# Projecting the values of the second cross-attention once per group, then gathering and transposing them

## The chip, the cores and the metric

The kernel runs on one core of a Trainium2 chip. The metric is the device time of one execution in microseconds (us), the median of several. Before the change it is 488.48 us (three runs, 486.96 to 489.23).

The engines are named as the profile names them: PE is TensorE (its weight loads stand as PEld), DVE is VectorE, ACT is ScalarE, POOL is GpSimd, SP is SyncE, which issues the DMAs. Each runs its own program in order and waits on semaphores for the others.

## The reference, cut to what matters

The model has two gated layers on `x` (16 batches, 128 tokens, 128 features), each of them a cross-attention to the same 120 context rows per batch and then a feed-forward block:

```python
x = x + tanh(g_xattn[0]) * L0_xattn(layernorm(x), ctx)   # 16 heads of 64
x = x + tanh(g_ffn[0])   * L0_ffn(layernorm(x))          # 64 units of 16
x = x + tanh(g_xattn[1]) * L1_xattn(layernorm(x), ctx)   # 16 heads of 8, strided keys
x = x + tanh(g_ffn[1])   * L1_ffn(layernorm(x))          # two of 16 experts, and a shared part
```

The change lies in `L1_xattn`. Its heads have strides 1, 2, 4, 8, repeated: head `h` sees every `s`-th context row only.

```python
K = ctx @ Wk.T + bk;  V = ctx @ Wv.T + bv          # (B, 120, 128)
for h in range(16):                                # 8 features a head
    s = [1, 2, 4, 8][h % 4]
    scores = einsum('btd,bsd->bts', Q[:, h], K[:, h, ::s]) / sqrt(8)
    head[h] = einsum('bts,bsd->btd', softmax(scores), V[:, h, ::s])
out = stack(head) @ Wo.T + bo
```

The mixing of probabilities and values needs `V` with context rows on the partitions: all 120 rows for stride 1, and the rows that strides 2, 4 and 8 keep, put together in blocks.

## The kernel before, in words

The 16 batches are worked in four groups of four (`GB` = 4). The first layer's attention is step a, everything from its feed-forward block's sums on to the output is step b, and the norms and turns for the group after next are step n. `steps()` (L370 to L395) and `end_steps()` (L397 to L418) give one order of pieces for all engines, in which a, b and n are interleaved; each engine runs those pieces that it has a function for. `run` (L441 to L454) unrolls this order three ways: once ahead of the loop with step a of group 0 and no step b; three times as a hardware loop (`Fori`, L452) with step b of group t, step a of group t+1 and step n of group t+2; and `tail_steps()` (L423 to L437) for step b of the last group alone. So step a runs four times (once ahead of the loop, three times in it) and step b four times (three times in the loop, once in the tail).

The pieces around the change:

- `a_c3`, late in step a: PE turns the four blocks of context rows (`c3_in`) into features on partitions, in PSUM bank 3 (`c3T`, 128 x 480). ACT copies them to SBUF as `c3_f32` (L1050), then rounds them to `c3_hi` (L1052); DVE makes the rest, `c3_lo`.
- `a_gather`, next in the order: POOL gathers the rows of strides 2, 4 and 8 out of `c3_f32` into `c3_g` (L625, L627), two copies of each stride, 120 + 90 columns per batch.
- `a_s2` and `a_up2`, behind it: PE multiplies for the first feed-forward block (L1283), ACT makes its eight units' activations (L1040). Between them PE goes on with `b_down4` and `b_bc` of the group before, which end the loop's body.
- `b_v1`, in the next pass of the loop, between `a_v` and `b_turn3`: PE projects the values of each batch with three matmuls (L1331 to L1333), one each for all rows, for stride 2, and for strides 4 and 8. `c3_f32` or `c3_g` is the stationary operand, the weights `vo1[:, 0, :]` the moving one, so that rows come out on partitions. DVE copies and masks the result into `vd` (L823 to L828). The banks for the four batches are 7, 6, 5 and 7 again in the loop, and 3, 4, 0, 1 in the tail.
- `b_turn3` and `b_q1`, behind it: PE turns the normed tokens into bank 6, ACT rounds them (`xt_hi`, L1032), DVE makes `xt_lo` (L659), and PE projects the queries, which ACT copies (L1071). `b_scores` (L1346) needs the queries and the masked keys.

A bank is taken again when its last reader has counted `bankN_moved` up (`wait_free`). The order of the work is written out by hand; there is no planner.

Of the kernel before, what the change touches and what calls it, by code (L numbers as in the profile page):

```python
# [15 lines left out]
P = 128  # L16
# [5 lines left out]
def gated_layers(nc, x, ctx_rows, g_xattn, g_ffn, ln_l_w, ln_l_b, ln_c_w, ln_c_b, wq0, wkv0, wo0, bo0,  # L22
# [36 lines left out]
    with es:  # L59
# [79 lines left out]
        c3_hi, c3_lo = sb("c3_hi", [P, ROWS], F32R), sb("c3_lo", [P, ROWS], F32R)  # L139
        c3_g = sb("c3_g", [P, GB, S + 90])  # L140
        k1 = sb("k1", [P, ROWS])
# [74 lines left out]
        use("wo", 4)  # L216
        use("c3T", 3)
        use(("xT", 0), 4)
        use("s2", 4)
# [100 lines left out]
        def full_of(name, t=0):  # L320
            return full[bank_of(name, t)]
# [11 lines left out]
        for name, n in [("x_loaded", 32), ("c3_loaded", 16), ("out_stored", 16),  # L333
                        ("a_bn", 1), ("a_stats", 1), ("a_var", 1), ("a_rstd", 1), ("x_normed", 1), ("c_normed", 1),
                        ("xb_ready", 1), ("a_hi", 2), ("a_split", 2), ("p_ready", 4 * GB), ("rden_hi_ready", GB), ("rden_split", GB),
                        ("b_bn", 3), ("b_stats", 3), ("b_var", 3), ("b_rstd", 3), ("b_normed", 3), ("xbias_ready", 2),
                        ("xt_f32_ready", 1), ("xt_hi_ready", 3), ("c3_hi_ready", 1), ("c3_split", 1), ("c3_gathered", 1),
                        ("hid_ready", UNITS - 1), ("kmask_ready", 2), ("s1_done", GB), ("max_ready", GB), ("shifted", GB), ("p1_ready", GB),
                        ("sums_ready", GB), ("rsum_ready", 1),
                        ("top_ready", 1), ("top_i_ready", 1), ("dlt_ready", 1), ("ex_ready", 1), ("gate_step", 7), ("dparts_ready", 1)]:  # L340
            signal(name, n)
# [55 lines left out]
        def end_steps():  # L397
# [10 lines left out]
            for i in range(EB):  # L408
                yield ("b_down4", i)
                if i + 2 < EB:  # L410
                    yield ("b_bc", i + 2)
                if i == 0:
                    yield ("a_ln2",)
                if i == 2:
                    yield from [("a_turn2",), ("a_c3",), ("a_gather",)]
                if i == 3:
                    yield from [("a_s2",), *[("a_up2", j) for j in range(UNITS)]]
            yield from [("n_split",), ("a_late", 3), ("b_out",)]  # L418
# [101 lines left out]
        def _(pool):  # L520
# [97 lines left out]
            def a_gather(t):  # L618
                wait_moved(pool, "c3T", t)
                pool.tensor_tensor(pool_cell[:], eps[:], eps[:], ALU.add)  # L620

                src = c3_f32[:].rearrange("p (b s) -> p b s", b=GB)
                for j in range(2):
                    for i, at in [(1, 0), (2, 2 * KEYS[1])]:
                        pool.tensor_copy(c3_g[:, :, at + j * KEYS[i]:at + (j + 1) * KEYS[i]], src[:, :, ::STRIDES[i]])  # L625
                    at = 2 * (KEYS[1] + KEYS[2]) + j * KEYS[3]
                    last = pool.tensor_copy(c3_g[:, :, at:at + KEYS[3]], src[:, :, ::STRIDES[3]])  # L627
                last.then_inc(sems["c3_gathered"], 1)

# [330 lines left out]
        def _(act):  # L960
# [87 lines left out]
            def a_c3(t):  # L1048
# [3 lines left out]
                act.copy(c3_hi[:], c3_f32[:]).then_inc(sems["c3_hi_ready"], 1)  # L1052

            def b_k1(t):
                wait_full(act, "k1", t)
# [54 lines left out]
            def a_ln2(t):  # L1110
                if not (isinstance(t, int) and t == 0):
                    act.activation(table_cell[:], eps[:], ACT.Exp)

            run(act, {"a_setup": a_setup, "a_late": a_late, "n_turn": n_turn, "a_q": a_q, "a_k": a_k, "a_v": a_v, "a_scores":
                      a_scores, "a_av": a_av, "a_ln2": a_ln2, "a_turn2": a_turn2, "a_up2": a_up2, "b_g2": b_g2, "a_c3": a_c3, "b_k1": b_k1, "b_kmask": b_kmask,
                      "b_turn3": b_turn3, "b_q1": b_q1, "b_exp": b_exp, "b_probs": b_probs, "b_mix": b_mix, "b_merge_turn": b_merge_turn,
# [3 lines left out]
        def _(pe):  # L1120
# [185 lines left out]
            def a_c3(t):  # L1306
# [4 lines left out]
                last.then_inc(full_of("c3T"), 1)  # L1311

            def b_k1(t):
                wait(pe, "c3_split", t, 1)
# [11 lines left out]
            def b_v1(t, b):  # L1326
                if b == 0:
                    wait(pe, "c3_gathered", t, 1)
                wait_free(pe, ("v1", b), t)
                pv = bank(("v1", b), t)  # L1330
                pe.matmul(pv[0:S, 0:D], c3_f32[:, b * S:(b + 1) * S], vo1[:, 0, :], start=True, stop=True)  # L1331
                pe.matmul(pv[0:S, D:2 * D], c3_g[:, b, 0:S], vo1[:, 0, :], start=True, stop=True)
                pe.matmul(pv[0:90, 2 * D:3 * D], c3_g[:, b, S:], vo1[:, 0, :], start=True, stop=True).then_inc(full_of(("v1", b), t), 1)  # L1333

# [96 lines left out]
            def b_down4(t, i):  # L1431
# [7 lines left out]
                if i == EB - 1:  # L1439
# [4 lines left out]
                     a_den, "a_av": a_av, "a_spread": a_spread, "a_wo": a_wo, "a_turn2": a_turn2, "a_s2": a_s2, "b_g2": b_g2,  # L1444
                     "b_down2": b_down2, "a_c3": a_c3, "b_k1": b_k1, "b_turn3": b_turn3, "b_q1": b_q1, "b_v1": b_v1, "b_scores":
                     b_scores, "b_probs": b_probs, "b_mix": b_mix, "b_merge": b_merge, "b_merge_turn": b_merge_turn, "b_out1":
# [32 lines left out]
```

## Time and profile before

| | before |
|---|---|
| median of three runs | 488.48 us |
| the profiled execution, its span (the page gives no other time for it) | 489.4 us |
| PE busy | 416.8 us, 85% of the span |
| DVE busy | 299.0 us, 61% |
| ACT busy | 221.4 us, 45% |
| POOL busy | 84.0 us, 17% |
| mean granted clock of TensorE | 0.948 |

The times of the rows are microseconds from the first instruction. A row of the timeline has the start, the busy time, the engine, the line of the kernel, the operation with its output and inputs, shapes (partitions x elements), how many instructions the row merges, and in brackets the idle time of the engine just before and who ended it; "issue" is idle time in which the engine waited for nothing that the profile shows. A float32 matmul stands as two instructions on PE, a transpose as one. Matmuls are pipelined, so that the distance of two starts is what one costs in a full stream, and the duration of one is longer. Names of tiles are without their numbers: `c_f` is `c3_f32`, `vo` is `vo1`, `xt_lo` the rest of the turned tokens, and what lies in the large tile `hid` (`q1`, `kmask` among others) is called `hid`.

### The profile page before, as it was taken

How to read it: one execution, taken by the hardware profiler on the slowest of the kernel's cores; microseconds unless marked ns; L12 is line 12 of the kernel's file. 1: busy time of each engine (PE TensorE's matmuls, PEld its weight loads, DVE VectorE, ACT ScalarE, POOL GpSimd, SP SyncE). 2: the span in 40 equal slices, each digit the busy share in tenths (PEclk: the TensorE clock that was granted, in tenths of full speed). 3: DMA queues.
4: the chain of work that ended last, by engine and by line, in shares of the span. 5: the costliest groups of instructions: out<-in, count | busy, mean ns of one | idle time of the engine just before them, and what ended most of it. 6: DMA issues, size and time to landing. Idle time of an engine off the chain costs nothing. (4 is left out here: it accounts for less than half of the span.)

```text
span 489.4 us, 9737 instructions
## 1 busy us (share of the span) xinstructions
PE 416.8 (85%) x3563; PEld 317.9 (65%) x3563; DVE 299.0 (61%) x942; ACT 221.4 (45%) x376; POOL 84.0 (17%) x154
## 2 busy tenths in 40 slices
PE   0889997989899995998989994998999999666497
PEld 0668784667678783576769773475778876534275
DVE  4828754556987562456988563164998664494443
ACT  3456527345642563154653464244454266234240
POOL 3851005030100040040100122040100121300000
PEclk9999997998999997998999998898999999889599
DMA  6720002000000002000000003000000001000000
GB/s 179 194 69 2 3 0 62 2 2 1 1 3 0 2 21 68 1 2 1 1 1 2 1 1 88 1 1 3 1 1 2 1 0 44 0 1 0 2 0 23
DMA packets 18235, 9.66 MB, mean 20 GB/s; under 512 B 4790, under 2 KB 17926, under 8 KB 18054
## 3 DMA queue, kind: packets, MB, share of 16 engines
q1 hardware_dynamic: 18182, 8.94, 6.7%
q8 instruction: 35, 0.57, 0.5%
q14 instruction: 18, 0.15, 0.1%
HBM read 7.89 MB, written 1.05 MB: 18 GB/s over the span
## 5 line engine op out<-in xcount | busy, mean ns | idle before, releaser
L606 POOL TENSOR_TENSOR b_rs<-b_mv,eps 128x4 f32<-128x4 f32 x12 | 2.4, 201 | 247.1 <-DVE b_mv L781 247.1
L1437 PE MATMUL ps<-down_w,hid 128*128 128x128 f32 x320 | 42.4, 282 | 0.2 <-ACT hid L1104 0.2
L1437 PEld LDWEIGHTS ps<-down_w,hid 128*128 128x128 f32 x320 | 38.2, 191 | 4.9 <-issue 4.1
L1027 ACT COPY qT<-ps 128x512 f32<-128x512 f32 x32 | 18.7, 585 | 49.6 <-PE ps L1241 49.6
L845 DVE TENSOR_REDUCE mx<-ps 128x4 f32<-128x480 f32 (+1 forms) x64 | 20.6, 386 | 27.1 <-PE ps L1346 27.0
L735 DVE COPY qT<-ps 128x512 f32<-128x512 f32 x16 | 11.0, 690 | 41.1 <-PE ps L1127 41.1
L946 DVE TENSOR_TENSOR hid<-ps,hid 128x512 f32<-128x512 f32 x32 | 21.6, 685 | 20.7 <-PE ps L1429 20.7
L746 DVE TENSOR_SCALAR probs<-probs 120x512 f32<-120x512 f32 x64 | 25.3, 422 | 14.3 <-ACT probs L1021 12.4
L1021 ACT ACTIVATE probs<-ps 120x512 f32<-120x512 f32 x64 | 32.7, 597 | 1.9 <-PE ps L1214 1.9
L1262 PE MATMUL ps<-wo_s,qT 128*128 128x128 f32 x256 | 32.3, 275 | 0.0
L1262 PEld LDWEIGHTS ps<-wo_s,qT 128*128 128x128 f32 x256 | 31.4, 191 | 1.2
L1241 PEld LDWEIGHTS ps<-probs,v 120*64 120x64 f32 x512 | 27.8, 137 | 6.7 <-issue 6.7
L1214 PE MATMUL ps<-qT,kT 64*120 64x128 f32 x512 | 31.9, 274 | 0.0
L1214 PEld LDWEIGHTS ps<-qT,kT 64*120 64x120 f32 x512 | 29.3, 180 | 3.5 <-issue 3.5
L1241 PE MATMUL ps<-probs,v 120*64 120x128 f32 x512 | 31.3, 275 | 0.0
L1104 ACT ACTIVATE hid<-ps 128x512 f32<-128x512 f32 x40 | 23.9, 598 | 13.6 <-PE ps L1127 11.2
L1032 ACT CAST xt_hi<-ps 128x512 fp32r<-128x512 f32 x12 | 7.0, 586 | 47.3 <-PE ps L1130 47.3
L1230 PE MATMUL ps<-probs,den_sel 120*32 120x128 f32 x512 | 20.9, 294 | 7.4 <-DVE probs L746 7.2
L761 DVE TENSOR_TENSOR qT<-ps,qT 128x512 f32<-128x512 f32 x32 | 20.9, 683 | 7.0 <-PE ps L1252 7.0
L1230 PEld LDWEIGHTS ps<-probs,den_sel 120*32 120x32 f32 x512 | 13.6, 117 | 16.9 <-DVE probs L746 12.6
L1130 PE MATMUL ps<-ident,p 128*120 128x128 f32 x112 | 16.0, 289 | 8.8 <-ACT p L1076 8.8
L1076 ACT ACTIVATE p<-p 128x900 f32<-128x900 f32 x14 | 13.4, 955 | 18.2 <-DVE p L859 18.2
(234 smaller groups left out, 982.8 us busy)
## 6 DMA issues: line engine op xcount, KB each, us to landing
c_in<-in_ctx_dram SPq DMA_DIRECT2D x10, 240.0 KB, 3.3
x_in<-in_x_dram SPq DMA_DIRECT2D x5, 256.0 KB, 3.2
kT<-in_L_xattn_Wkv_dram SPq DMA_DIRECT2D x1, 1024.0 KB, 7.9
hid<-in_L_ffn_w_dram SPq DMA_DIRECT2D x2, 512.0 KB, 5.4
out_dram<-xs SPq DMA_DIRECT2D x4, 256.0 KB, 2.3
kT<-in_L_xattn_Wq_dram SPq DMA_DIRECT2D x1, 512.0 KB, 5.8
wo_s<-in_L_xattn_Wo_dram SPq DMA_DIRECT2D x1, 512.0 KB, 7.0
hid<-in_L_ffn_sfc_dram SPq DMA_DIRECT2D x3, 128.0 KB, 4.2
```

The source lines that it names most:

```text
L746: dve.tensor_scalar(probs[:, c], probs[:, c], EXP_LOW, EXP_HIGH, ALU.max, ALU.min).then_inc(sems["p_ready"], 1)
L761: dve.tensor_tensor(qT[:, i, :], bank(("spread", i)), qT[:, i, :], ALU.mult).then_inc(moved_of(("spread", i)), 1)
L845: last = dve.tensor_reduce(by_heads(mx[:], i), by_keys(s, i), AX.X, ALU.max)
L946: dve.tensor_tensor(hid[:, i, :], bank(("bc", i)), hid[:, i, :], ALU.mult).then_inc(moved_of(("bc", i)), 1)
L1021: act.activation(probs[:, c], bank(("s", b, c))[0:S].rearrange("p (i n) -> p i n", i=4), ACT.Exp, scale=DH ** -0.5).then_inc(moved_of(("s" ...
L1027: act.copy(qT[:, 4 * i:4 * i + 4, b * N:(b + 1) * N], bank(("av", b, i)).rearrange("p (a n) -> p a n", a=4))\
L1104: act.activation(dst, bank(("up4", i)), ACT.Silu).then_inc(moved_of(("up4", i)), 1)
L1214: last = pe.matmul(bank(("s", b, c + s))[0:S, i * N:(i + 1) * N], kT[r, pair, rows], qT[r, pair, b * N:(b + 1) * N], start=True, stop=True)
L1230: last = pe.matmul(bank(("den", b))[32 * j:32 * j + 32, b * N:(b + 1) * N], den_sel[0:S, r, :], p_of(4 * r + j), start=(r == 0), stop=(r = ...
L1241: last = pe.matmul(bank(("av", b, i))[64 * s:64 * s + 64, a * N:(a + 1) * N], v0[:, b % 2, h * DH:(h + 1) * DH], p_of(h), start=True, stop ...
L1262: last = pe.matmul(bank("wo")[:, b * D:(b + 1) * D], qT[:, i, b * N:(b + 1) * N], wo0_s[:, i, :], start=(i == 0 and b == 0), stop=(i == PA ...
L1437: last = pe.matmul(bank("down4")[:, b * D:(b + 1) * D], hid[:, i, b * N:(b + 1) * N], down_w[:, i, :], start=(i == EB and b == 0), stop=(i ...
```

## The change

The values are projected in step a, once per group, with the features on the partitions: a new piece `a_vT`. PE multiplies `vo1[:, 0, :]` (now stationary) with all 480 columns of `c3_f32`, one float32 matmul into bank 3, which `c3T` has just left; ACT copies the result to `vT` in SBUF. POOL gathers from `vT` in place of `c3_f32`, into `vT_g`. `b_v1` then holds no projection any more: it transposes the three pieces of `vT` and `vT_g` of each batch into the same banks as before, and DVE reads them as before. In the order, `a_vT` comes behind `a_s2` and ahead of `a_up2`, and `a_gather` is moved behind `a_vT`.

```diff
-        c3_g = sb("c3_g", [P, GB, S + 90])
+        vT, vT_g = sb("vT", [P, ROWS]), sb("vT_g", [P, GB, S + 90])
...
         use("c3T", 3)
+        use("vT", 3)
...
                 if i == 2:
-                    yield from [("a_turn2",), ("a_c3",), ("a_gather",)]
+                    yield from [("a_turn2",), ("a_c3",)]
                 if i == 3:
-                    yield from [("a_s2",), *[("a_up2", j) for j in range(UNITS)]]
+                    yield from [("a_s2",), ("a_vT",), ("a_gather",), *[("a_up2", j) for j in range(UNITS)]]
...
             def a_gather(t):
-                wait_moved(pool, "c3T", t)
+                wait_moved(pool, "vT", t)
...
-                src = c3_f32[:].rearrange("p (b s) -> p b s", b=GB)
+                src = vT[:].rearrange("p (b s) -> p b s", b=GB)
...
+            def a_vT(t):
+                wait_full(act, "vT", t)
+                act.copy(vT[:], bank("vT")[:, 0:ROWS]).then_inc(moved_of("vT"), 1)
...
+            def a_vT(t):
+                wait_moved(pe, "c3T", t)
+                wait_free(pe, "vT", t)
+                pe.matmul(bank("vT")[:, 0:ROWS], vo1[:, 0, :], c3_f32[:], start=True, stop=True).then_inc(full_of("vT"), 1)
...
             def b_v1(t, b):
                 if b == 0:
-                    wait(pe, "c3_gathered", t, 1)
+                    wait(pe, "v1_gathered", t, 1)
                 wait_free(pe, ("v1", b), t)
                 pv = bank(("v1", b), t)
-                pe.matmul(pv[0:S, 0:D], c3_f32[:, b * S:(b + 1) * S], vo1[:, 0, :], start=True, stop=True)
-                pe.matmul(pv[0:S, D:2 * D], c3_g[:, b, 0:S], vo1[:, 0, :], start=True, stop=True)
-                pe.matmul(pv[0:90, 2 * D:3 * D], c3_g[:, b, S:], vo1[:, 0, :], start=True, stop=True).then_inc(full_of(("v1", b), t), 1)
+                turn(pv[0:S, 0:D], vT[:, b * S:(b + 1) * S])
+                turn(pv[0:S, D:2 * D], vT_g[:, b, 0:S])
+                turn(pv[0:90, 2 * D:3 * D], vT_g[:, b, S:]).then_inc(full_of(("v1", b), t), 1)
```

## Rows read from the trace of the kernel before

**Rows 1.** The page's first part: busy time, share of the span, instructions of each engine.
```profile
PE 416.8 (85%) x3563; PEld 317.9 (65%) x3563; DVE 299.0 (61%) x942; ACT 221.4 (45%) x376; POOL 84.0 (17%) x154
```

**Rows 2.** The waits of PE: total us, times, longest us.
```profile
PE ps L1127 <- issue: 6.1, 2, 3.2
PE ps L1123 <- issue: 5.8, 2, 3.0
```

**Rows 3.** The timeline of PE where the loop jumps back the second time.
```profile
296.68 2.10 PE L1437 MATMUL ps<-down_w,hid 128*128 128x128 f32 x16
301.73 0.49 PE L1123 MATMUL ps<-lat_hi,wq_hi 128*128 128x512 f32 x1 [2.95 <-issue]
302.06 0.40 PE L1124 MATMUL ps<-lat_hi,wq_lo 128*128 128x512 f32 x1
305.63 0.79 PE L1127 MATMUL ps<-lat_lo,wq_hi 128*128 128x512 f32 x1 [3.17 <-issue]
```

**Rows 4.** The timeline around the value projections, second pass of the loop, all engines.
```profile
211.38 0.38 PE L1331 MATMUL ps<-vo,c_f 128*120 128x128 f32 x2
...
212.78 0.21 DVE L828 TENSOR_TENSOR vd<-ps,mask_b 90x64 f32<-90x64 f32 x1
...
213.17 0.21 DVE L828 TENSOR_TENSOR vd<-ps,mask_b 90x64 f32<-90x64 f32 x1
...
214.00 0.60 PE L1130 MATMUL ps<-ident,b_nrm 128*128 128x128 f32 x4
...
214.63 0.59 ACT L1032 CAST xt_hi<-ps 128x512 fp32r<-128x512 f32 x1 [2.47 <-PE ps L1130]
...
216.07 0.49 PE L1123 MATMUL ps<-xt_hi,qk_hi 128*128 128x512 f32 x1 [0.16 <-DVE xt_lo L659]
...
218.03 1.02 PE L1346 MATMUL ps<-hid 64*128 64x450 f32 x4 [0.32 <-ACT hid L1071]
```

**Rows 5.** The timeline around the turned context, second pass of the loop, all engines.
```profile
292.13 0.57 ACT L1050 COPY c_f<-ps 128x480 f32<-128x480 f32 x1
...
293.98 1.05 PE L1437 MATMUL ps<-down_w,hid 128*128 128x128 f32 x8
...
294.18 4.12 ACT L1040 ACTIVATE hid<-ps,up_c,fcol 128x512 f32<-128x512 f32 x6 [0.85 <-PE ps L1127]
...
295.20 1.27 POOL L602 TENSOR_TENSOR xb<-x_in,bo_b 128x512 f32<-128x512 f32 x1
...
298.16 1.47 ACT L1040 ACTIVATE hid_more<-ps,up_c,fcol 128x512 f32<-128x512 f32 x2
...
306.46 0.59 ACT L1006 COPY qT<-ps 128x512 f32<-128x512 f32 x1 [6.83 <-PE ps L1127]
```

**Rows 6.** The timeline of PE: a stream of transposes, and wide float32 matmuls.
```profile
335.56 1.09 PE L1130 MATMUL ps<-ident,p 128*120 128x128 f32 x8 [1.95 <-ACT p L1076]
...
427.30 1.78 PE L1346 MATMUL ps<-hid 64*128 64x450 f32 x8 [0.82 <-ACT hid L1071]
```

**Rows 7.** The timeline of the tail: the last value projections and the queries.
```profile
423.30 0.64 PE L1331 MATMUL ps<-vo,c_f 128*120 128x128 f32 x2
...
424.17 0.69 DVE L659 TENSOR_TENSOR xt_lo<-ps,xt_hi 128x512 fp32r<-128x512 f32 x1 [1.83 <-ACT xt_hi L1032]
...
425.53 0.48 PE L1123 MATMUL ps<-xt_hi,qk_hi 128*128 128x512 f32 x1
```

**Rows 8.** The timeline of PE ahead of the loop, behind the first feed-forward matmul.
```profile
79.57 0.63 PE L1123 MATMUL ps<-lat_hi,wq_hi 128*128 128x512 f32 x1
...
80.00 0.63 PE L1124 MATMUL ps<-lat_hi,wq_lo 128*128 128x512 f32 x1
```

**Rows 9.** Stretches: length, busy us (instructions) by engine, granted clock, DMA share, GB/s.
```profile
303.00:309.00 6.00, 3.37 (x8) 1.45 (x8) 0.00 (x0) 1.17 (x2) 0.00 (x0) 0.50 0.23 59
310.00:336.00 26.00, 23.47 (x141) 16.26 (x140) 13.18 (x46) 9.97 (x18) 4.92 (x9) 1.00 0.01 2
```

**Rows 10.** The page's third part: DMA queue, kind: packets, MB, share of 16 engines.
```profile
q8 instruction: 35, 0.57, 0.5%
```

More of the change, by code:

```diff
@@ L336, in gated_layers @@
                         ("b_bn", 3), ("b_stats", 3), ("b_var", 3), ("b_rstd", 3), ("b_normed", 3), ("xbias_ready", 2),
-                        ("xt_f32_ready", 1), ("xt_hi_ready", 3), ("c3_hi_ready", 1), ("c3_split", 1), ("c3_gathered", 1),
+                        ("xt_f32_ready", 1), ("xt_hi_ready", 3), ("c3_hi_ready", 1), ("c3_split", 1), ("v1_gathered", 1),
                         ("hid_ready", UNITS - 1), ("kmask_ready", 2), ("s1_done", GB), ("max_ready", GB), ("shifted", GB), ("p1_ready", GB),
@@ L618, in a_gather @@
             def a_gather(t):
-                wait_moved(pool, "c3T", t)
+                wait_moved(pool, "vT", t)
                 pool.tensor_tensor(pool_cell[:], eps[:], eps[:], ALU.add)
-                src = c3_f32[:].rearrange("p (b s) -> p b s", b=GB)
+                src = vT[:].rearrange("p (b s) -> p b s", b=GB)
                 for j in range(2):
                     for i, at in [(1, 0), (2, 2 * KEYS[1])]:
-                        pool.tensor_copy(c3_g[:, :, at + j * KEYS[i]:at + (j + 1) * KEYS[i]], src[:, :, ::STRIDES[i]])
+                        pool.tensor_copy(vT_g[:, :, at + j * KEYS[i]:at + (j + 1) * KEYS[i]], src[:, :, ::STRIDES[i]])
                     at = 2 * (KEYS[1] + KEYS[2]) + j * KEYS[3]
-                    last = pool.tensor_copy(c3_g[:, :, at:at + KEYS[3]], src[:, :, ::STRIDES[3]])
-                last.then_inc(sems["c3_gathered"], 1)
+                    last = pool.tensor_copy(vT_g[:, :, at:at + KEYS[3]], src[:, :, ::STRIDES[3]])
+                last.then_inc(sems["v1_gathered"], 1)
             def b_k1(t):
@@ L1114, in _ @@
             run(act, {"a_setup": a_setup, "a_late": a_late, "n_turn": n_turn, "a_q": a_q, "a_k": a_k, "a_v": a_v, "a_scores":
-                      a_scores, "a_av": a_av, "a_ln2": a_ln2, "a_turn2": a_turn2, "a_up2": a_up2, "b_g2": b_g2, "a_c3": a_c3, "b_k1": b_k1, "b_kmask": b_kmask,
+                      a_scores, "a_av": a_av, "a_ln2": a_ln2, "a_turn2": a_turn2, "a_up2": a_up2, "b_g2": b_g2, "a_c3": a_c3, "a_vT": a_vT, "b_k1": b_k1, "b_kmask": b_kmask,
                       "b_turn3": b_turn3, "b_q1": b_q1, "b_exp": b_exp, "b_probs": b_probs, "b_mix": b_mix, "b_merge_turn": b_merge_turn,
@@ L1444, in _ @@
                      a_den, "a_av": a_av, "a_spread": a_spread, "a_wo": a_wo, "a_turn2": a_turn2, "a_s2": a_s2, "b_g2": b_g2,
-                     "b_down2": b_down2, "a_c3": a_c3, "b_k1": b_k1, "b_turn3": b_turn3, "b_q1": b_q1, "b_v1": b_v1, "b_scores":
+                     "b_down2": b_down2, "a_c3": a_c3, "a_vT": a_vT, "b_k1": b_k1, "b_turn3": b_turn3, "b_q1": b_q1, "b_v1": b_v1, "b_scores":
                      b_scores, "b_probs": b_probs, "b_mix": b_mix, "b_merge": b_merge, "b_merge_turn": b_merge_turn, "b_out1":
```

## The prediction

> **What bounds the kernel now.** The page's first part says where to look: PE is busy 416.8 of 489.4 us, no other engine over 61% [rows 1]. So the first question of each edit is whether PE's own order gets longer or shorter there, and whether PE is the one that the others wait for at that place. The chain of waits accounts for a small share of the span only; I go by PE's waits and by the timeline. Of PE's waits the largest that comes back in the loop names no engine at all: "issue", twice at L1123 and twice at L1127, 11.9 us in all [rows 2]. The timeline places it. The loop's last product ends at 298.8; the first product of the next pass starts 2.95 us later, the second follows, and then PE stands still again for 3.17 us [rows 3]. At the first jump back the same two instructions wait (the count of two in rows 2). On the two ways without a jump, into the loop and out of it, neither wait occurs. PE runs without its instructions there, and this matters below. Then the timeline of the two stretches that the change edits: the value projections [rows 4] and the turned context [rows 5].
>
> **What the value stretch gets back.** Twelve float32 matmuls of 128 columns run from 211.38 to 214.00, where the turn of the normed tokens begins [rows 4]: 2.62 us, 0.218 each, as two instructions 0.109 apart. A transpose of the same shape is one instruction: eight of them are done in 1.09 us, and without the last one's own duration (0.27) the seven distances come to 0.117 each [rows 6]. Twelve transposes cost 1.40 us, so PE needs 1.22 us less in each of the four groups.
>
> In the loop not all of that is on the path. The fourth batch uses the first one's bank again, and the turn behind it the second one's. DVE releases the first at 212.99 (212.78 + 0.21) and the second at 213.38 [rows 4], and these times do not hang on PE: DVE is busy with the norm ahead of them and runs into them without idle time. So the three transposes of the fourth batch start at about 213.05, end their issue at 213.40, and the turn starts at 213.43 where it started at 214.00: 0.57 us. From there each step waits for the one before: ACT's rounding right after the turn (214.63, after 2.47 us idle), the queries on PE, which waited for DVE's `xt_lo` (216.07), and the scores, which waited for ACT's copy (218.03) [rows 4]. All of them move by 0.57. Bounds: 0, if DVE's masking were the limit all through, and 1.22. I take 0.57; three passes give 1.7 us.
>
> In the tail the first two batches are projected while PE would wait anyway. The other two start at 423.30 at the low clock, and the queries follow at 425.53, although `xt_lo` is there at 424.86 [rows 7]. Six transposes at half the clock (2 x 0.117 each) end 1.2 us earlier than the matmuls, so the queries can start at 424.9: 0.6 us at most, and at least 0. I take 0.45, since part of the queries' products then runs at the low clock. Gains together: 2.15 us.
>
> **What the new projection costs.** One float32 matmul of 480 columns, two instructions. At 0.109 us per 128 columns [rows 4] that is 0.41 each, 0.82 together. The lower bound is 0.45, from the 450-column instructions of rows 6 (1.78 us for eight, two at a time in different halves of the array, which this one can't do); the upper is 1.64, the same at the low clock. I take 0.82, the row of the same operands. In the loop it goes in ahead of the product at 293.98, which starts without idle time [rows 5], and PE goes on without a gap to the end of the body. So it is paid in full in three passes. Ahead of the loop PE also has no gap behind that place, and its distance there is 0.43 [rows 8], the low clock; I take 0.85 for it, as the low clock ends at some later time all the same. Four projections: 3.3 us. PE's wait for `c3_f32` costs nothing: the copy ends at 292.70, 1.3 us ahead of that place [rows 5]; without this cover all of PE's remaining body would wait with it.
>
> ACT's new copy costs 0.57 (that of `c3_f32`) and, being ahead of the eight activations, makes them wait for the projection: they start at about 295.5 in place of 294.18 and end 1.35 us later than now, at 301.0 [rows 5]. Behind them ACT waits 6.83 us, until PE has left the jump [rows 5], so that is hidden; the copies of the next pass, which stand behind it in ACT's queue, have that room. POOL's gather (from the copy's end at 292.70 to 295.20, when its next piece starts [rows 5]) moves by 3 us, and with it the sum `xb`, for which SP's next load of `x` waits. That load stands behind the store of the output in SP's queue, and the store waits for PE's end of the body; nothing is late. The gathered values are read behind the jump, which takes over 6 us alone [rows 3]. In the tail, where there is no jump, a whole feed-forward block lies between; were that too short, the tail would pay up to those 3 us.
>
> **What the jump makes of it.** Between the two stalls lie just two weight loads and two matmuls with the register work for their waits [rows 3]. At both jumps the second stall is at the same instruction, so I read it as a fixed place in PE's program: the end of a block of instructions whose successor is fetched only when the block is entered. The change lengthens PE's program ahead of the loop by five instructions: two weight loads, two matmuls, and one for the second of the two waits. The loop's head then lies five instructions nearer to that place. I count six between head and stall (the four of the rows and two for registers). So the two stalls meet, and the two matmuls come out behind the second. Their price is two distances of the low clock, 0.43 each [rows 8], since the granted clock behind a jump is 0.50, 1.2 GHz, and 1.00 later [rows 9]. Per jump 0.86 at most; 0 if the place doesn't move; below that the rival that follows. I take 0.7, as part of the work only moves out of the slow stretch: 1.4 us for two jumps.
>
> The rule that bears on it, in the Trainium skill, "Runtime: NRT & Kernel Launch", section "Instruction fetch mechanics": instructions come in blocks of 16 KiB (256 instructions), and a taken branch to a block outside the window has to fetch it first. The trace agrees in two things, the stalls at jumps alone and a queue named "instruction" with 0.57 MB in 35 packets [rows 10], 16 KB each. By that rule the sum changes with the place of a block's edge, and one more instruction would take a whole stall out.
>
> **The sum.** +3.3 for four projections, -1.7 and -0.45 for the values, +1.4 for the jumps: +2.55 us. The profiled execution, 489.4, would become 491.9. Its span is 0.9 above the median of the runs, 488.48, which would become 491.0.
>
> **Rivals.**
> - The loop's head crosses the edge (faster). If five instructions are enough to bring the head into the next block, the second stall goes at both jumps: 6.1 us less [rows 2], and the 1.4 aren't paid. 2.55 - 1.4 - 6.1 = -4.95: 483.5. For it: the margin is one instruction by my count. Against: four instructions are seen between head and stall, so that it must be five or fewer. It decides from a sixth instruction on, or from one register instruction fewer than I count. Chance 0.10.
> - The values give back all of it, the jumps cost nothing. 3.3 - 3 x 1.22 - 0.6 = -0.96: 487.5. For it: PE is the busy engine. Against: the banks' release times by DVE. Chance 0.16, together with mixed cases that end below 489.
> - DVE hides the gain: the three loop gains are 0. 3.3 + 1.4 - 0.45 = 4.25: 492.7. For it: DVE's two releases are 0.39 apart [rows 4], and three transposes take 0.35, so that DVE is the slower of the two from there on. Against: the turn on PE needs only the second batch's bank. Chance 0.12.
> - The clock answers to the lighter stretch. In the tail the clock had risen when the queries began (0.48 against 0.64 [rows 7]), behind matmuls that are now half as many instructions. If it stays low through the queries and the first scores, the eight score matmuls take twice their 1.78 us [rows 6] and the queries' three 0.2 more each: +2.4, 493.4. Against: transposes are instructions of the same length. Chance 0.12.
>
> **How the numbers follow.** My forecast, +2.55 with its own range of 489.6 to 492.4, has 0.50. About 0.5% (2.44 us) is what a measurement of this kernel can tell from no change: 486.04 and 490.92 are the bounds. Faster: the first rival and a little, 0.11. Slower: the last two rivals, 0.24, and half of the forecast, 0.26: 0.50. Within: the rest, 0.39. The range of 8 in 10 leaves out the first rival (0.10) and the upper end of the last: 487.0 to 493.3.
>
> **What would show it.** In the profile after: twelve single instructions in 1.6 to 2.1 us where 24 took 2.62, with PE waiting for DVE before the last batch; the turn of the normed tokens 0.5 to 0.6 us earlier against the last value matmul of step a; two instructions of 0.41 ahead of `b_down4` and the eight activations beginning 1.3 us later; at both jumps one long idle time of 6 to 7 us, or two with nothing between them, ahead of the first product. I am wrong if only one stall of 3 us is left at a jump, if PE waits for ACT's activations or for the gather, or if the stretch from the turned context to the jump doesn't grow by 0.8.

## The result, and the profile after

| | before | after |
|---|---|---|
| median, first measurement | 488.82 us (486.96 to 489.23, 4 runs) | 498.02 us (495.71 to 498.33, 4 runs) |
| median, measured again later | 490.28 us (23 runs) | 498.13 us (497.0 to 499.82, 6 runs) |
| span of the profiled execution | 489.4 us | 495.9 us |

The ratio is 1.0158, with an interval of 1.0115 to 1.02; measured again it is 1.018 (1.0141 to 1.0218). These ratios are as recorded and need not equal the quotient of two medians, which is 1.0188 here and 1.016 for the later measurement. The change makes the kernel 8 to 9 us slower. The forecast was 491.0 with a range of 487.0 to 493.3, so the time lies outside it.

Executions of one program differ here by up to 12 us (of before, 485.7 to 498.0), the longer ones at a lower mean granted clock, so that a median says what a kernel takes and a profile only where the time went in that one execution. An execution's time is about 2 us above its span (after: 498.05 at 495.9).

First the steps that PE takes, answering [rows 1] and [rows 2]. The page's first part of the kernel after:

```profile
PE 417.2 (84%) x3523; PEld 315.9 (64%) x3523; DVE 297.9 (60%) x942; ACT 223.1 (45%) x380; POOL 82.3 (17%) x154
```

PE has 40 matmuls less and is busy 0.4 us longer, in a span that is 6.5 us longer. Its waits after (total us, times, longest us):

```profile
PE ps L1128 <- issue: 13.7, 2, 7.3
PE ps L1135 <- DVE vd L829: 1.5, 3, 0.5
```

Where [rows 2] had two waits of about 3 us per jump at two lines, there is one of up to 7.3 us at one line (L1128 is the old L1123). The second row is new: PE waits for DVE ahead of a batch's transposes, once in each of three passes. PE's timeline at the second jump, which answers [rows 3]:

```profile
297.66 2.10 PE L1447 MATMUL ps<-down_w,hid 128*128 128x128 f32 x16
...
307.01 0.79 PE L1128 MATMUL ps<-lat_hi,wq_hi 128*128 128x512 f32 x1 [7.25 <-issue]
...
307.60 0.63 PE L1129 MATMUL ps<-lat_hi,wq_lo 128*128 128x512 f32 x1
...
308.03 0.63 PE L1132 MATMUL ps<-lat_lo,wq_hi 128*128 128x512 f32 x1
```

From the last product's end (299.76) to the start of the third product of the next pass it takes 8.27 us, where [rows 3] give 6.85 (298.78 to 305.63); at the first jump 7.51 in place of 6.44 (186.88 to 194.39, and 186.27 to 192.71). Next the value stretch of the second pass, answering [rows 4]:

```profile
212.06 0.27 PE L1135 MATMUL ps<-ident,vT 128*120 128x128 f32 x1
...
213.71 0.33 PE L1135 MATMUL ps<-ident,vT 128*120 128x128 f32 x1 [0.51 <-DVE vd L829]
...
214.10 0.66 PE L1135 MATMUL ps<-ident,b_nrm 128*128 128x128 f32 x4
```

It takes 2.04 us from the first value transpose to the turn of the normed tokens, where [rows 4] had 2.62, and PE waits for DVE ahead of the fourth batch. And the turned context, answering [rows 5]:

```profile
294.15 0.97 PE L1321 MATMUL ps<-c_f,vo 128*128 128x480 f32 x2
...
294.95 1.05 PE L1447 MATMUL ps<-down_w,hid 128*128 128x128 f32 x8
...
295.15 0.56 ACT L1057 COPY vT<-ps 128x480 f32<-128x480 f32 x1 [1.66 <-PE ps L1321]
...
295.92 0.73 POOL L626 COPY vT_g<-vT 128x240 f32<-128x240 f32 x2
```

The projection puts the next product off by 0.80 us (294.15 to 294.95). All these are small. The large one shows in the page's second part, PEclk in 40 slices, and only at its end. The tenths of after:

```profile
PEclk9999998999999997998999996899999999776599
```

Before, the same row ends in 889599. The tail in stretches says it in us. The cuts are at the third gate product (L1396 before), the tail's start (its first `b_g2` product), the first scores of the tail, its `b_out1` and its gate product. The columns are start and end, length, busy us (instructions) of PE, PEld, DVE, ACT and POOL, granted clock, DMA share, GB/s. The kernel before:

```profile
386.36:411.53 25.17, 24.85 (x157) 19.53 (x156) 15.66 (x56) 17.22 (x28) 5.90 (x11) 1.00 0.04 11
411.53:427.30 15.77, 10.86 (x60) 7.51 (x59) 6.84 (x33) 4.73 (x8) 4.87 (x9) 0.89 0.05 17
427.30:451.78 24.48, 15.15 (x121) 9.93 (x121) 16.21 (x51) 9.07 (x15) 0.00 (x0) 0.93 0.00 1
451.78:460.29 8.51, 2.42 (x12) 1.73 (x12) 3.85 (x16) 2.03 (x3) 1.22 (x2) 0.55 0.00 0
```

The same stretches of the kernel after:

```profile
386.92:412.90 25.98, 25.66 (x160) 19.91 (x159) 15.51 (x56) 17.23 (x29) 5.46 (x11) 1.00 0.04 10
412.90:428.29 15.39, 9.08 (x48) 5.05 (x47) 6.67 (x33) 5.18 (x9) 4.89 (x9) 0.90 0.06 17
428.29:457.52 29.23, 19.89 (x120) 12.90 (x120) 16.21 (x51) 9.38 (x15) 0.00 (x0) 0.68 0.00 1
457.52:466.81 9.29, 3.20 (x13) 2.50 (x13) 3.86 (x16) 2.04 (x3) 1.22 (x2) 0.50 0.00 1
```

Set against each other, these make up the difference of the two spans: from the start to the first gate product -0.20, the two loop passes +0.76 (225.33 to 226.09; these two single executions say little here, as the passes of one and the same loop differ by up to 3.2 us), to the tail's start +0.81 (the projection), to the scores -0.38, from the scores to `b_out1` +4.75, to the gate +0.78; the rest is equal. The stretch of +4.75 holds the same work, and DVE, ACT and POOL are as busy as before. PE is busy 4.74 us longer in it, at a granted clock of 0.68 in place of 0.93. The queries ahead of it and the scores that begin it, in the kernel after:

```profile
425.82 0.79 PE L1128 MATMUL ps<-xt_hi,qk_hi 128*128 128x512 f32 x1 [0.75 <-DVE xt_lo L660]
...
428.29 3.37 PE L1356 MATMUL ps<-hid 64*128 64x450 f32 x8 [0.82 <-issue]
```

The queries wait for `xt_lo` now, and the eight score matmuls take 3.37 us in place of the 1.78 of [rows 6].

### The profile page after: what moved, and what is told of

The parts are those of the page before. It is cut to its first block, busy times and chain, and to the rows that moved or that the text cites. A ratio compares the mean times of both kernels' runs of the same rounds, so it can differ in the third digit from the quotient of the medians.

```text
span 495.9 us, 9737 instructions
## 1 busy us (share of the span) xinstructions
PE 417.2 (84%) x3523; PEld 315.9 (64%) x3523; DVE 297.9 (60%) x942; ACT 223.1 (45%) x380; POOL 82.3 (17%) x154
## 4 chain that ended last, share of the span: by engine, by line
PE 61%; DVE 17%; issue 10%; ACT 7%; POOL 2%; SPq 2%; DMA 1%; ACTq 0%; POOLq 0%; DVEq 0%
PE ps L1447 8%; PE ps L1128 7%; PE ps L1135 6%; PE ps L1132 6%; PE ps L1129 6%; PE ps L1267 4%; PE ps L1373 4%; PE ps L1300 3%; PE ps L1235 3%; PE ps L1356 3%; DVE mx L846 3%; PE ps L1246 3%; DVE p L860 2%; DVE b_nrm L788 2%; PE ps L1439 2%
## 5 line engine op out<-in xcount | busy, mean ns | idle before, releaser
L1128 PE MATMUL ps<-lat_hi,wq_hi 128*128 128x512 f32 x32 | 17.7, 554 | 14.7 <-issue 13.7
L1235 PE MATMUL ps<-probs,den_sel 120*32 120x128 f32 x512 | 19.5, 280 | 7.6 <-DVE probs L747 7.6
L1128 PEld LDWEIGHTS ps<-lat_hi,wq_hi 128*128 128x128 f32 x32 | 7.4, 231 | 27.3 <-issue 25.6
L1373 PE MATMUL ps<-hid,vd 120*64 120x128 f32 x256 | 19.3, 297 | 4.8 <-ACT hid L1086 4.8
```

The costliest lines, as they stand in the source:

```text
L1128: pe.matmul(dst, hi, rhi, start=True, stop=False)
L1235: last = pe.matmul(bank(("den", b))[32 * j:32 * j + 32, b * N:(b + 1) * N], den_sel[0:S, r, :], p_of(4 * r + j), start=(r == 0), stop=(r = ...
L1373: last = pe.matmul(bank("mix")[64 * h:64 * h + 64, b * N:(b + 1) * N], vd[:, b, k, h, :], p1T[:, h, k * N:(k + 1) * N], start=(k == 0), st ...
```

## The experiments

The question is where 8 to 9 us come from when the steps that were forecast make 2.55. Three theories were held against each other: the transposes, being lighter than the matmuls, let the clock fall in the tail (the prediction's fourth rival); the projection does it, by making the tail start later or in another way; the merged stall at the jump does it. Beside them stood the prediction's reading of the jump, that the loop's head lies a few instructions ahead of the end of a block. The kernel before was measured beside each experiment, on the same chip; ratios are to those measurements. A "tail" below is the length from the third gate product to the fourth in the profiled execution: 73.93 us before, 79.89 after.

**The jump.** Seven instructions that do nothing, put ahead of the loop, in the kernel before (e1) and two in the kernel after (e2), whose program is five longer already:

```diff
                     for k in range(5, 8):
                         pe.wait_ge(moved[k], setup_uses[k])
+                    for _ in range(14):          # two waits in one instruction; 4 in e2
+                        pe.wait_ge(s_ident, 1)
```

> The kernel before, with seven instructions that do nothing (waits that are long met) on PE ahead of the loop. Place theory (the second stall behind each jump back is the edge of a block of PE's program, six instructions behind the loop's head): the head crosses the edge, one of the two stalls of 2.9 to 3.2 us goes at both jumps, the idle time of PE named issue falls from 11.9 to about 6, and the time falls by about 6 us, to 482.5. Rival (the second stall is no matter of place, but belongs to each jump, as the fetch competes with the loads of x): both stalls stay and the time stays within 1 us of 488.8.

> The changed kernel, with two such instructions on PE ahead of the loop. Place theory: the one idle time of 6.5 to 7.3 us at a jump becomes 3, and the two products behind it run 3.5 us earlier: 7 us less than the changed kernel, 491. If the stall is no matter of place: 498, as the changed kernel.

Measured, with the kernel before at 492.48 us beside them: e1 483.94 us, ratio 0.9807 (0.9727 to 0.9887); e2 489.03, 0.9845 (0.9751 to 0.994). PE's timeline of e1 at the second jump:

```profile
295.54 0.79 PE L1123 MATMUL ps<-lat_hi,wq_hi 128*128 128x512 f32 x1 [2.71 <-issue]
296.13 0.63 PE L1124 MATMUL ps<-lat_hi,wq_lo 128*128 128x512 f32 x1
296.56 0.63 PE L1127 MATMUL ps<-lat_lo,wq_hi 128*128 128x512 f32 x1
```

One stall per jump is left and the second is gone: two passes take 216.06 us in place of 225.33. So the first rival's mechanism is real; the change's five instructions only fall short of its edge, and two more (e2) cross it. By the Trainium skill, "Runtime: NRT & Kernel Launch", section "Instruction fetch mechanics", a taken branch to a block of instructions outside the window has to wait until that block is fetched. The runs agree: five instructions more make the two stalls of some 3 us meet, seven more leave one of them. With one stall in both, e2 is 5.1 us above e1 by the medians of four executions each (1.9 by the ratios), where the terms without the jump give 1.15, and its tail is 77.79 us long against 73.94.

**The tail's transposes.** e3 is the kernel after with the tail's value transposes done twice; e4 the kernel before with transposes of the context itself in the tail in place of the value matmuls, so that the projection is left out there.

```diff
+                if in_tail(t):                                  # e3, ahead of the same three
+                    turn(pv[0:S, 0:D], vT[:, b * S:(b + 1) * S])
+                    turn(pv[0:S, D:2 * D], vT_g[:, b, 0:S])
+                    turn(pv[0:90, 2 * D:3 * D], vT_g[:, b, S:])
...
+                if in_tail(t):                                  # e4, in place of the matmuls
+                    turn(pv[0:S, 0:D], c3_f32[:, b * S:(b + 1) * S])
...
```

> The changed kernel with the twelve value transposes of the tail done twice, so that PE has as many instructions there as with the matmuls. Theory of the lighter tail (with half the instructions ahead of the queries the granted clock stays at 0.5 through queries, scores and mixing, which is 5 of the 9 us): the clock of the tail is again as before, the time falls by 4 to 5 us, to 493.5. Rival, timing (the low stretches of the tail hang on when the tail begins, whatever runs in it): no change, 498, or a change of either sign with the same instructions.

> The kernel before, with the projection of the values left out in the tail: its twelve matmuls there are transposes of the context itself, all else as before. Theory of the lighter tail: the low stretches of the tail get longer as in the changed kernel and the time rises by 4 to 5 us, to 493.5, though PE has less to do. Rival, timing: the tail begins when it did, so the time falls by the 0.45 us that I forecast for the tail, to 488.4.

Measured: e3 491.39 us, ratio 0.9947 (0.9903 to 0.999); e4 493.53, 0.9956 (0.99 to 1.0012). The kernel before had 492.48 beside them too. More transposes take the loss away in e3, as the theory of the lighter stretch has it (ten of its eleven executions are below 493; the profiled one is the eleventh, 496.47, with a tail of 78.87). Fewer and lighter instructions in e4 do not raise the time by the 4 to 5 us of that theory, and do not lower it either: the median is 1 us above the kernel before, the profiled tail 76.76 us against 73.93. The two don't agree, and a second edit was needed.

**The projection alone.** e5 is the kernel after once more. e6 is the kernel before with `a_vT` added as in the change, its result unused and the values still by matmuls:

```diff
+            def a_vT(t):                                        # PE; ACT copies as in the change
+                wait_moved(pe, "c3T", t)
+                wait_free(pe, "vT", t)
+                pe.matmul(bank("vT")[:, 0:ROWS], vo1[:, 0, :], c3_f32[:], start=True, stop=True).then_inc(full_of("vT"), 1)
```

> The changed kernel once more, in more rounds. Executions of the kernel before lie between 487 and 497 us, and the more time at the low clock, the longer. At an equal mean granted clock (0.928) the kernel before spans 494.5 and the changed one 495.9. Theory: the change itself costs the 2 to 3 us of my sum at an equal clock, and the rest of the 9 us of the first comparison is how much low clock the executions happened to have; then over many executions the changed kernel is 2 to 5 us over the one before. Rival: the change itself lowers the clock, in every set of executions: 6 to 9 us again.

> The kernel before with the new projection added (PE's matmul, ACT's copy), while the values are still projected as before, three matmuls a batch; the added result is not read. It shows what the projection costs by itself: two instructions of 0.41 us, the end of the loop's body 0.82 later, activations 1.35 later, the two products behind the second stall of the jump. By my sum 3.3 + 1.4 = 4.7 us over the kernel before. If the copy on ACT or the later gather were on the path, it would be more than 6.

Measured: e5 498.13 us, ratio 1.018 (1.0141 to 1.0218); e6 499.75, 1.0168 (1.0108 to 1.0229). The last two stretches of e6's tail:

```profile
431.60:460.82 29.22, 19.84 (x120) 12.87 (x121) 16.19 (x51) 9.39 (x15) 0.00 (x0) 0.68 0.00 1
460.82:470.10 9.28, 3.19 (x12) 2.50 (x13) 3.85 (x16) 2.04 (x3) 1.22 (x2) 0.50 0.00 1
```

They are the two of after, to 0.01 us and the same clock, with matmuls for the values. So the transposes are not needed for the loss; the projection (with the five instructions that it brings) is enough. Not all of e6's executions need have that tail: two of the six took 494.31 and 495.89 us at a mean clock of 0.95, the others 499.19 to 502.68 at 0.93 to 0.94. What the values give back cannot be read from e5 against e6: the medians put e5 1.6 us lower, the ratios 0.6 us higher.

**The clock taken out of the tail.** e7 (before) and e8 (after) have 50 extra 512-column matmuls in the tail alone (the expectation of e7 says 44), where PE waits, so that it is never long without work; e18 is e6 with the same:

```diff
+            def busy(t, n, k):
+                for _ in range(n if in_tail(t) else 0):
+                    pe.matmul(ps[:, k, :], wq_hi[:, 0:P], wq_hi[:, 0:512], start=True, stop=True)
...
             def b_turn3(t):
+                busy(t, 8, 2)
                 norm(t, 1)
...                                          # and so in eight other pieces of the tail
```

> The kernel before, in its tail with extra matmuls on PE (0.23 us each at the full clock, 44 in all) where PE waits for other engines; their result is not read. If the low clock of the tail is set by how little PE has to do there, the low stretches of the tail go, the spread of the executions (487 to 497) closes, and the time falls to about 484. If not, they stay, and the time rises by what the extra matmuls take from the path.

> The changed kernel with the same extra matmuls in its tail. With the low clock of the tail out of play, what remains against the kernel before with them is the change by itself: 2.5 us by my sum (486.5 against 484). If the change costs 6 us or more also then, the clock of the tail is not the reason of the miss.

> The kernel before with the projection added (its result unused, the values still by matmuls) and with the extra matmuls in the tail's waits. With the changed kernel, the same extra matmuls left low stretches in the tail (6.8 and 3.4 us) where the kernel before had none. If the shorter value stretch of transposes is what lets the clock fall there, this kernel shows none, and its tail is about 72 us from the third gate product to the fourth, 0.8 of it the projection. If the projection and the merged stall do it, it shows the same low stretches and a tail of about 75. By the terms of the prediction its time is that of the busy kernel before (487.3) plus 3.3 and 1.4: 492.

Measured: e7 487.29 us, ratio 0.9948 (0.9921 to 0.9974); e8 490.66, 1.0016 (0.9983 to 1.0049); e18 490.96, 1.0033 (1.0003 to 1.0064). With the tail kept at work the change costs 3.4 us (e7 to e8, measured side by side), near the 2.55 of the forecast. The tail's stretches from its start to the gate, of e18 first and then of e8:

```profile
413.59:428.32 14.73, 12.22 (x70) 7.81 (x69) 6.69 (x33) 5.20 (x9) 4.90 (x9) 1.00 0.07 19
428.32:452.34 24.02, 19.61 (x144) 12.94 (x144) 16.20 (x51) 9.08 (x15) 0.00 (x0) 1.00 0.00 1
452.34:460.26 7.92, 5.49 (x29) 4.14 (x29) 3.87 (x16) 2.04 (x3) 1.22 (x2) 1.00 0.00 1
```

The kernel e8:

```profile
412.69:428.08 15.39, 11.59 (x57) 6.77 (x57) 6.67 (x33) 5.19 (x9) 4.88 (x9) 0.89 0.06 17
428.08:452.94 24.86, 21.30 (x144) 13.54 (x144) 16.19 (x51) 9.09 (x15) 0.00 (x0) 0.93 0.00 1
452.94:461.45 8.51, 6.56 (x28) 4.89 (x28) 4.09 (x16) 2.04 (x3) 1.22 (x2) 0.85 0.01 3
```

They differ in the values and in what the gather reads. With matmuls the clock stays at 1.00; with twelve transposes it falls in all three stretches, which take 2.09 us more (0.66, 0.84, 0.59), although the transposes themselves are shorter. So the fourth rival's mechanism is there after all, at about its price (+2.4), once the larger loss is taken away. This rests on profiled executions (e7 and e12 below are at 1.00 with matmuls, e16 at 0.91 to 0.94 with transposes) and on a lower mean clock over all executions, 0.963 for e8 and 0.970 for e18; the medians of e8 and e18, on two chips, are too close to show 2 us.

**The tail's start.** The projection makes the tail start 0.8 us later. e9 delays it in the kernel before by four extra matmuls (0.94 us), e10 and e11 in the kernel after by five and ten more (1.17 and 2.34 us):

```diff
                 if part == 0:
+                    busy(t, 4, 2)
                     wait_free(pe, "g2", t)
```

> The kernel before with four extra matmuls on PE (0.23 us each, 0.94 together) at the very start of its tail, where PE has no gap; the result is not read. That is about what the new projection adds ahead of the tail. With the projection added to the kernel before and its tail's matmuls kept, the tail (from the third to the fourth first product of the gate) took 79.88 us as in the changed kernel, 73.93 before: so it was not the transposes that lengthened it. Theory of timing: a tail that begins later meets the clock's low stretches at other places; 0.94 us of added work move the time by much more than that, to 493 or above, most likely. Rival: the added work costs itself, 0.9 us, 490 to 491.

> The changed kernel with five such matmuls (1.17 us) at the start of its tail. Theory of timing: the low stretches of the tail lie at other places than in the changed kernel, and the time moves by more than the 1.17 us that is added, up or down (490 or 502 as well as 499). Rival: 499.3, the changed kernel plus the added work.

> The changed kernel with ten such matmuls (2.34 us) at the start of its tail. Theory of timing: as the run with five, at another place; at one of the two the tail should come out shorter than 79.9 us although it has more to do. Rival: 500.5, the changed kernel plus the added work.

Measured: e9 492.15 us, ratio 1.0016 (0.9976 to 1.0056); e10 498.7, 1.0167 (1.0125 to 1.0209); e11 497.18, 1.0128 (1.0078 to 1.0178). e9's executions fall into two groups: six spans of 486.4 to 488.8 us and six of 491.3 to 494.2. The profiled one is of the second group, and its tail is again that of after:

```profile
411.08:426.47 15.39, 10.49 (x59) 6.75 (x59) 6.03 (x32) 3.80 (x6) 4.88 (x9) 0.90 0.06 17
426.47:455.71 29.24, 19.84 (x121) 12.88 (x121) 16.22 (x51) 9.38 (x15) 0.00 (x0) 0.68 0.00 1
455.71:464.99 9.28, 3.19 (x12) 2.49 (x12) 3.86 (x16) 2.03 (x3) 1.22 (x2) 0.50 0.00 0
```

So the long tail can come without the projection and without transposes. That the later start makes it more frequent is not shown: of the kernel before, 4 of 17 executions beside e9 have a span of 491.3 or more, and 9 of 19 beside e1, and e9's ratio is 1.00. Both profiled executions of the changed kernel (after and e5) have the long tail, and the mean clock of its other eight (0.928 to 0.938) fits it. A further shift doesn't lead out of it in e10 (53.23 us for the three stretches named next). In e11 the three stretches from the tail's start to the gate take 51.60 us, where they take 53.91 in after: 2.34 us of extra work came nearly free, which speaks for low stretches whose place hangs on when the tail begins.

**The merged stall alone, and the projection without it.** e13 and e17 are the kernel before with five do-nothing instructions (the diff of e1 with 10 in place of 14): the loop's head lies as in the changed kernel. e14 is the kernel after with 251 of them at PE's start, so that the head lies in the block as in the kernel before; e15, its control, the kernel before with 256, a whole block by the prediction's reading:

```diff
-            pe.wait_ge(s_ident, 1)
+            for _ in range(503):                 # 513 in e15
+                pe.wait_ge(s_ident, 1)
```

> The kernel before, with five instructions that do nothing on PE ahead of the loop: its head then lies where that of the changed kernel lies, and the two stalls of each jump meet in one, with no projection added and no work in the tail touched. Theory A (the merged stall at the jump brings the loop's end and the tail into the other case of the granted clock): the tail looks as after, about 79.9 us from the third gate product to the fourth, and the time is 496 to 498. Theory B (the projection, and with it 0.8 us more ahead of each jump and ahead of the tail, does that): the tail stays at about 74, the jump costs 1.1 to 1.4 us more in each pass, and the time is 490.5 to 493.

> The kernel before with the five do-nothing instructions once more, on the chip of this call. If the merged stall by itself puts the tail into the longer case most of the time, most of its executions are 5 to 10 us above those of the kernel before on the same chip, at a mean clock of about 0.93, as four of six were, and the median is 495 to 498. If those four were chance, most lie at 486 to 492 with a mean clock of 0.945 to 0.96.

> The kernel after, with 251 instructions that do nothing at PE's start, where it waits for the first tokens anyway: the loop's head then lies 256 instructions further than in the kernel before, so in the same place of a block, and the two stalls of each jump are apart again. Theory A (merged stall): the tail is back at about 74 us and the time at 490.5 to 492.5 (the four projections less the gain of the values: 1.2 more than before). Theory B (projection): the tail stays at about 80 and the time at 495 to 498. By both, the two loop passes get 2 to 2.5 us shorter than after, about 224.

Measured: e13 497.52 us, but from six executions of which two were at 488.52 and 491.88; e17 491.96, twelve executions, ten of them up to 493.08, ratio 1.0028 (0.999 to 1.0066). The four long ones of e13 were not met again: with both, 6 of 18 are long, where 5 of 23 were of the kernel before beside e17. The jump of e17 is that of the changed kernel:

```profile
305.70 0.79 PE L1123 MATMUL ps<-lat_hi,wq_hi 128*128 128x512 f32 x1 [6.82 <-issue]
```

So the merged stall alone costs some 1.4 us (0.0028 of 489.89, with an interval of -0.5 to 3.2), which agrees with the forecast, and it does not put the tail into the long case in most executions. e14 508.33 us, e15 505.09; ratios 1.0374 (1.0319 to 1.0429) and 1.0296 (1.0234 to 1.0357). Both jumps of both show two stalls again; e14's second:

```profile
315.20 0.49 PE L1128 MATMUL ps<-lat_hi,wq_hi 128*128 128x512 f32 x1 [2.54 <-issue]
315.53 0.40 PE L1129 MATMUL ps<-lat_hi,wq_lo 128*128 128x512 f32 x1
318.54 0.80 PE L1132 MATMUL ps<-lat_lo,wq_hi 128*128 128x512 f32 x1 [2.61 <-issue]
```

So the picture of before comes back when the head is 256 instructions further (a shorter period that divides 256 is not excluded), and the place of the head decides. The start cost far more than the 8 us expected (first matmul at 29.84 us in e15, 12.52 before). Set against its control the change costs 3.2 us without the merged stall, where the terms give 1.15 (the intervals overlap); the tail is 78.01 us against 73.95, 0.81 of it the projection.

**Both aids together.** e12 is the kernel before with seven do-nothing instructions and the extra matmuls of e7; e16 the kernel after with two and those of e8.

> The kernel before with both edits that made it faster: seven instructions that do nothing ahead of the loop (one stall less at each jump) and the extra matmuls in the tail's waits (no low clock there). If the two are independent: 490.3 less 8 to 9 for the stalls, less 3 for the tail: 479. If the second only moves low stretches about, 481 to 484, as with the first alone.

> The kernel after with both aids: two instructions that do nothing ahead of the loop (the head in the next block, as in the kernel before with seven) and the extra matmuls in the tail's waits. Against the kernel before with both aids (477.05) it tells what the change costs where neither the second stall nor a low clock in the tail is in play. By the prediction's terms without the jump, 3.3 - 1.7 - 0.45 = +1.15: 478.2. If more of it is paid than I counted: over 479.5. If the change is worth something once its side effects are gone: under 477.

Measured: e12 477.05 us, ratio 0.9759 (0.9709 to 0.981); e16 482.2, 0.9824 (0.9771 to 0.9876). e12 is 2.4% below the kernel before without any change to the values. The difference of the ratios, 0.0065, is 3.2 us, that of the medians 5.2, and the intervals overlap; by the terms it should have been 1.15. The tail has 2.3 of it (74.15 against 71.83): 0.8 for the projection, and 1.5 in three stretches granted 0.92, 0.91 and 0.94 in e16 and 1.00 in e12.

## Why the prediction was wrong

- **The values in the loop: right, but for a little.** In each pass the turn of the normed tokens comes 0.57 us earlier against the first value product, as forecast (0.58 in the rows above, by rounding), with PE waiting for DVE ahead of the fourth batch as said; DVE didn't hide the gain (third rival). The queries and the scores move by 0.52 (scores 6.13 us behind the first value product, 6.65 before), where the prediction had all of them move by 0.57.
- **The projection: right.** 0.82 forecast, 0.80 seen. ACT's copy, the later activations (from 295.61, 1.43 later than in [rows 5]) and the later gather cost nothing: the sum `xb` starts at 297.77, and no engine waits for it or for the gather.
- **The jump: right in kind, and its size about right.** The stalls merged at both jumps. Forecast were 0.7 each, 0.86 at most. The third product comes later by more than that: 5.57 to 7.18 us behind the last one, 6.38 on average, in five traces with the loop's head of before (before, e4, e7, e9, e15), and 6.79 to 8.44, 7.54 on average, in ten with the merged stall. But part of it is made up behind, as the prediction had it: the two loop passes take 223.9 us on average in those five traces and 225.7 in the six of the changed loop (after, e3, e5, e8, e10, e11), 1.8 more, where the forecast's terms for them give 1.9. The five instructions alone (e17) cost 1.4 by the ratio, too uncertain to tell more.
- **The tail: the step that failed.** The term was -0.45, "since part of the queries' products then runs at the low clock", and behind the scores the sum had no term at all, as if the rest kept the clock of before. The gap to `xt_lo` closed as said: the queries, which [rows 7] show at 425.53, wait for it now (425.82, after 0.75 idle). The stretch up to the scores came out at -0.38, near the term, but by luck: the low clock lay elsewhere, so that the last six transposes ran at the full clock (0.11 us apart) and all of the queries at the low one. Behind that the tail's price was missing: from the scores to the gate it gets 5.5 us longer, at a granted clock of 0.68 and 0.50 where before had 0.93 and 0.55. The fourth rival named this place and put it at +2.4, with a chance of 0.12. It looked only as far as the first scores, and only at the transposes; e6 shows the same scores at the low clock (3.37 us) behind matmuls.

What the runs settle: the change costs 7.9 us as it is (e5) and 3.4 us with the tail kept at work (e7 to e8), so 4.5 us of the loss are TensorE's low clock in the tail; the profiles of before and after have 5.2 there (48.76 to 53.91 us from the tail's start to the gate). The projection with its five instructions is enough for it (e6), and the five instructions alone are not (e17). With transposes and the projection but no merged stall (e2, e14) the tail is still some 3 us longer than the control's, beside the projection itself (from the scores to `b_out1` 26.67 and 26.90 us at 0.82, where e1 and e15 have 24.77 and 24.49). About 2 us of low clock come with the transposes where nothing else makes the clock fall (e8 against e18). What stays open: why the projection leads into the long tail nearly always. The later start by itself does not in e9, and shifts of the changed kernel (e10, e11) did not leave it. Of the projection's other effects, 0.8 us more ahead of each jump and of ACT's work behind it, none was tried by itself, nor was the projection with matmul values and without the merged stall.

The prediction's sum also took the span of 489.4 for the time of that execution; two other executions of before with that span took 491.3 and 491.5. The forecast adds the difference to the median, so it does not hang on this.

## What to carry to other kernels

Where the engine that bounds the kernel waits often, as in a tail with one group left, price an edit with the stretch's granted clock as well as with its instructions: read the clock of each stretch, and ask what the edit does to each of them, down to the end. An edit that shortens work there can lose more to the clock than it gains (e8 against e18: 2.09 us longer in the tail, where 0.45 less was forecast), and filling the waits with work whose result nobody reads tells how much of a difference is the clock's. One profiled execution is not enough where executions of one program differ by more than the edit is worth. And where a jump stalls twice, the place of the loop's head in the program was worth more here than this edit of its body: seven do-nothing instructions gained some 8 us (483.94 against 492.48).

## What the runs showed of the hardware

- The same work, from the scores to `b_out1`, took 24.35 us (e17, clock 0.93) to 29.23 us (after, 0.68) in the traces without extra work there. Two lengths come back to 0.02 us in different kernels, 24.48 and 24.49 (before, e13, e15) and 29.22 to 29.24 (after, e5, e6, e9); others lie between (24.77 in e1, 26.67 in e2, 27.38 in e11). With extra matmuls and matmul values it took 24.0 at 1.00 (e7, e12, e18).
- The cost of a jump on TensorE depends on the place of its target. From the last product to the third of the next pass it takes 3.1 to 3.9 us with the head seven instructions further than in before (e1, e2, e12, e16), 5.5 to 7.2 with the head of before or 256 further (e14 and e15 among them), and 6.8 to 8.4 with it five further.
- 256 do-nothing instructions at TensorE's start put its first matmul off by some 17 us (12.52 to 29.84; kernels without them begin at 11.9 to 14.1), about 68 ns each, and the time by 13.4 (e15 against the kernel before beside it).
